# Second attention stage: the context's and the gate's products on fp16 halves, low halves split by VectorE and GpSimd

## The diff under test

The context is read in the second attention as fp16 halves that the first stage has already made and now also stores (`dram_ctx_halves`); the fp32 context is still loaded for the scores. The weights of the context's projection, of its values and of the gate are split into halves by VectorE, the gate's in iteration 0. ScalarE, having taken the two attended results out, writes their high half; VectorE writes the low half of the first (`low_first`), GpSimd that of the second (`low_both`), and the gate's products wait for both. The probabilities are transposed ahead of the products of the rows and not behind them, and VectorE normalises them ahead of adding the expert rows.

```diff
@@ first attention: SyncE's queue, and GpSimd's split of the context
-                    if inside(b):
-                        if due(b):
-                            sp.wait_ge(ctx_split, 3 * b)
+                    if 0 < b <= NB:
+                        sp.wait_ge(ctx_split, 3 * b)
+                        sp.dma_start(tile(ctx16_d, b - 1), ctx16.rearrange("p h c t -> p (h c t)")).then_inc(ctx16_st, 16)
+                    if inside(b):
                         sp.dma_start(ctxT[:, 0, :, :], ctx_tile(b)).then_inc(ctx_ld, 16)
...
+                        if due(b):
+                            pool.wait_ge(ctx16_st, 16 * b)
                         pool.tensor_copy(ctx16[:, 0, :, :], ctxT[:, 0, :, :]).then_inc(ctx_split, 1)
@@ second attention: SyncE
+            def load_halves(sp, b):
+                if inside(b):
+                    sp.dma_start(ctxh[:, b % 2, :, :, :].rearrange("p h c t -> p (h c t)"), tile(ctx16_d, b)).then_inc(ctx_ld[b % 2], 16)
+
+            def first_halves(sp):
+                for b in range(2):
+                    load_halves(sp, b)
...
                     load_ctx(sp, b + 2)
+                    load_halves(sp, b + 2)
@@ GpSimd
+                def low_both(b):
+                    if inside(b):
+                        pool.wait_ge(both_ready, 2 * b + 2)
+                        if due(b - 1):
+                            pool.wait_ge(gate_done, b - 1)
+                        pool.tensor_tensor(both16[:, b % 2, 1, DC:2 * DC, :], both[:, b % 2, 1, :, :], both16[:, b % 2, 0, DC:2 * DC, :],
+                                           ALU.subtract).then_inc(b_low, 1)
...
                 for b in range(NB + 4):
                     norm2(b - 2)
+                    low_both(b - 1)
                     for c in turn.get(b, ()):
                         scatter(*c)
@@ ScalarE
-                        act.activation(both[:, b % 2, :, :, :].rearrange("p d c t -> p (d c t)"), psum[:, 5, :], ACT.Copy).then_inc(both_ready, 1)
+                        act.activation(both[:, b % 2, :, :, :].rearrange("p d c t -> p (d c t)"), psum[:, 5, :], ACT.Copy, scale=X_SCALE).then_inc(both_ready, 1)
+                        act.wait_ge(both_ready, 2 * b + 1)
+                        if due(b - 1):
+                            act.wait_ge(gate_done, b - 1)
+                        act.activation(both16[:, b % 2, 0, :, :].rearrange("p c t -> p (c t)"), both[:, b % 2, :, :, :].rearrange("p d c t -> p (d c t)"),
+                                       ACT.Copy).then_inc(both_ready, 1)
...
                     gate(b - 1)
+                    pT_out(b)
                     x2T_out(b - 2)
                     rows_out(b + 1)
-                    pT_out(b)
                     normalise_x(b + 2)
@@ TensorE
-                        project(ms, ctxT[:, b % 2, :, :], 0).then_inc(ts_done, 1)
+                        for o in range(DC):
+                            for k, (c, px, pw) in enumerate(parts):
+                                i = pe.matmul(psum[:, 0, o * P:(o + 1) * P], ms16[:, pw, c, o * P:(o + 1) * P], ctxh[:, p, px, c, :],
+                                              start=(k == 0), stop=(k == len(parts) - 1))
+                        i.then_inc(ts_done, 1)
...
-                        project_v(wvs, ctxT[:, b % 2, :, :], 2).then_inc(vs_done, 1)
+                        for k, (c, px, pw) in enumerate(parts):
+                            i = pe.matmul(psum[:, 2, 0:D + 1], ctxh[:, p, px, c, :], wvs16[:, pw, c, :], start=(k == 0), stop=(k == len(parts) - 1))
+                        i.then_inc(vs_done, 1)
...
-                        pe.wait_ge(both_ready, b + 1)
+                        pe.wait_ge(b_low, 2 * b + 2)
+                        if b == 0:
+                            pe.wait_ge(w_split, 10)
                         if due(b):
                             pe.wait_ge(x3_ready, b)
+                        parts = [(c, px, pw) for c in range(2 * DC) for px, pw in ((0, 0), (0, 1), (1, 0))]
                         for o in range(DC):
-                            for c in range(2 * DC):
-                                i = pe.matmul(psum[:, 6, o * P:(o + 1) * P], wg[:, c, o * P:(o + 1) * P], both[:, b % 2, c // DC, c % DC, :],
-                                              start=(c == 0), stop=(c == 2 * DC - 1))
+                            for k, (c, px, pw) in enumerate(parts):
+                                i = pe.matmul(psum[:, 6, o * P:(o + 1) * P], wg16[:, pw, c, o * P:(o + 1) * P], both16[:, b % 2, px, c, :],
+                                              start=(k == 0), stop=(k == len(parts) - 1))
...
                     gate(b - 1)
+                    transpose_p(b)
                     transpose_x3(b - 2)
                     from_rows(b + 1)
-                    transpose_p(b)
@@ VectorE
+                def low_first(b):
+                    if inside(b):
+                        dve.wait_ge(both_ready, 2 * b + 2)
+                        if due(b - 1):
+                            dve.wait_ge(gate_done, b - 1)
+                        dve.tensor_tensor(both16[:, b % 2, 1, 0:DC, :], both[:, b % 2, 0, :, :], both16[:, b % 2, 0, 0:DC, :],
+                                          ALU.subtract).then_inc(b_low, 1)
+
+                def split_gate():
+                    dve.tensor_scalar(wg16[:, 0, :, :], wg[:, :, :], W_SCALE, None, ALU.mult).then_inc(w_split, 1)
+                    dve.wait_ge(w_split, 9)
+                    dve.scalar_tensor_tensor(out=wg16[:, 1, :, :], in0=wg[:, :, :], scalar=W_SCALE, in1=wg16[:, 0, :, :],
                                              op0=ALU.mult, op1=ALU.subtract).then_inc(w_split, 1)
...
                     softmax(b)
+                    if b == 0:
+                        split_gate()
+                    low_first(b - 1)
                     low_rows(b + 1)
                     g = last_of(b - 3)
+                    normalise(b)
                     add_experts(b + 2)
-                    normalise(b)
```

More of the change, by code:

```diff
@@ L99, in build @@
         ys_d = dram("expert_rows0", (BLOCKS0 * P, D))
+        ctx16_d = nc.dram_tensor("dram_ctx_halves", (T, 2 * D), F16, kind="Internal").ap()
         ids = [dram_ids("ids0", SPARE0 + P, 2), dram_ids("ids1", SPARE1, 2)]
@@ L345, in first_attention @@
             kv_high, kv_low, ctx_split = psem("kv_high"), psem("kv_low"), psem("ctx_split")
+            ctx16_st = sem("ctx16_st")
             x1_st, xs_st, stage_ld = load_sems("x1_st"), load_sems("xs_st"), load_sems("stage_ld")
@@ L498, in a_sync @@
                 sp.wait_ge(s_const, 64)
+                sp.wait_ge(ctx16_st, 16 * NB)
                 for p in range(2):
@@ L1547, in b_pe, with b_sync @@
                     down(j - 1)
-            def b_sync(sp, first_rows):
+            def b_sync(sp, first_rows, first_halves):
                 def transpose_x(j):
@@ L1590, in b_sync @@
                         first_rows(sp)
+                first_halves(sp)
                 for p in range(2):
@@ L1620, in second_attention @@
             x16 = sa("x16", [P, 2, 2, DC, P], F16)
+            ctxh = sa("ctxh", [P, 2, 2, DC, P], F16)
+            ms16, wvs16 = sa("ms16", [P, 2, DC, D], F16), sa("wvs16", [P, 2, DC, D + 1], F16)
             w_split, x_high, x_low = psem("c_wsplit"), psem("c_xhigh"), psem("c_xlow")
@@ L1635, in second_attention @@
             both = sa("both", [P, 2, 2, DC, P])
+            late = region(SHARED + WEIGHTS + STAGED, 41 * 1024)
+            both16 = late("c_both16", [P, 2, 2, 2 * DC, P], F16)
+            wg16 = late("c_wg16", [P, 2, 2 * DC, D], F16)
+            b_low = psem("c_blow")
             th = sa("th", [P, 2, DC, P])
@@ L1650, in second_attention @@
             xs_st, scat = load_sems("c_xs_st"), [sem(f"c_scat{i}") for i in range(NS)]
-            x2_steps, x2_ready, n1_stat, n1_rstd, xn_ready, xt_done, xnT_ready = (psem(f"c_{n}") for n in (
-                "x2s", "x2", "n1stat", "n1rstd", "xn", "xt", "xnT"))
+            x2_steps, x2_ready, n1_rstd, xn_ready, xt_done, xnT_ready = (psem(f"c_{n}") for n in (
+                "x2s", "x2", "n1rstd", "xn", "xt", "xnT"))
             ts_done, tc_done, ts_out, tc_out, vs_done, vc_done, vs_ready, vc_ready = (psem(f"c_{n}") for n in (
@@ L1767, in norm1 @@
                         p = b % 2
-                        pool.wait_ge(n1_stat, b + 1)
+                        pool.wait_ge(x2_steps, 3 * b + 3)
                         if due(b - 1):
@@ L1861, in ctx_out @@
                 def ctx_out(b):
-                    turned_out(b, 0, tsT, ts_done, ts_out, SC)
+                    turned_out(b, 0, tsT, ts_done, ts_out, SC / (CTX_SCALE * M_SCALE))
                 def rows_out(b):
@@ L1896, in gate @@
                         for c in range(DC):
-                            i = act.activation(th[:, b % 2, c, :], psum[:, 6, c * P:(c + 1) * P], ACT.Tanh, bias=bg[:, c:c + 1], scale=0.5)
```

(49 more changed lines are left out.)

## What the kernel has to compute

```python
Q_char, Q_sub = _linear(char_emb, Wq_c, bq_c), _linear(subword_emb, Wq_s, bq_s)   # char: rows, subword: context
K_sub, V_sub = _linear(subword_emb, Wk_s, bk_s), _linear(subword_emb, Wv_s, bv_s)
K_char, V_char = _linear(char_emb, Wk_c, bk_c), _linear(char_emb, Wv_c, bv_c)
char2sub = softmax(Q_char @ K_sub.T * scale) @ V_sub
sub2char = softmax(Q_sub @ K_char.T * scale) @ V_char
gate = sigmoid(concat([char2sub, sub2char]) @ Wg.T + bg)
x = x + gate * char2sub + (1 - gate) * sub2char
```

## Baseline

| | us |
|---|---|
| median of 3 runs | 1407.54 |
| lowest, highest | 1401.09, 1409.43 |
| the profiled execution, its time | 1408.28 |
| its span | 1406.0 |
| busy over the span: TensorE, VectorE, ScalarE, GpSimd | 1321.4, 874.1, 833.5, 749.9 |
| busy from 860 to 940 us, inside the second attention (80 us): TensorE, VectorE, ScalarE, GpSimd | 78.72, 69.05, 52.20, 64.06 |

### Profiler output for the unedited kernel

One profiled execution on the slowest core, in us unless ns is written; L12 is line 12 of the kernel. 1 busy time (PEld: TensorE's weight loads), 2 busy tenths in 40 slices (PEclk: granted clock), 3 DMA queues, 4 the chain that ended last, 5 costly groups with the idle time before them and its releaser, 6 DMA issues.

```text
span 1406.0 us, 38441 instructions
## 1 busy us (share of the span) xinstructions
PE 1321.4 (94%) x13285; PEld 1067.6 (76%) x13285; DVE 874.1 (62%) x2398; ACT 833.5 (59%) x1948; POOL 749.9 (53%) x1035
## 2 busy tenths in 40 slices
PE   5999999998899999999998899999986999999997
PEld 4777777776566666666665899999973999999996
DVE  5888888988533232323232688888874666666664
ACT  4788888886354555555552666666643555555543
POOL 6458888786633333333331557888855344444323
PEclk9999999999799999999999999999996999999999
DMA  4345435443299999999997233333313556654541
GB/s 129 100 125 139 111 104 125 113 118 67 55 170 172 204 176 171 175 172 173 176 169 146 80 92 92 94 102 97 95 58 74 146 151 149 148 141 126 141 124 54
DMA packets 299964, 177.61 MB, mean 126 GB/s; under 512 B 232094, under 2 KB 278400, under 8 KB 299780
## 3 DMA queue, kind: packets, MB, share of 16 engines
q1 hardware_dynamic: 278196, 140.44, 45.5%
q0 software_dynamic: 18608, 32.21, 9.2%
q10 hardware_dynamic: 2976, 2.52, 0.6%
HBM read 93.44 MB, written 31.97 MB: 89 GB/s over the span
## 4 chain that ended last, share of the span: by engine, by line
PE 66%; ACT 9%; DMA 7%; DVE 7%; issue 5%; POOL 3%; SPq 2%; ACTq 0%; DVEq 0%; POOLq 0%
PE psum L2500 15%; PE psum L1541 10%; PE psum L1521 9%; PE psum L2517 7%; DMA b_hT<-b_h 4%; PE psum L2042 4%; PE psum L2032 2%; PE psum L1952 2%; PE psum L1958 2%; PE psum L866 2%; PE psum L1991 1%; DVE mx L1088 1%; PE psum L1997 1%; ACT pT L726 1%; ACT qeo L680 1%
## 5 line engine op out<-in xcount | busy, mean ns | idle before, releaser
L2500 PE MATMUL psum<-d_xT,d_w 128*128 128x256 f16 (+1 forms) x2304 | 221.5, 255 | 0.0
L1436 DVE SCALAR_TENSOR_TENSOR b_h<-b_hid,b_h 128x1024 f16<-128x1024 f32 x71 | 87.0, 1225 | 212.7 <-ACT b_h L1471 212.7
L2500 PEld LDWEIGHTS psum<-d_xT,d_w 128*128 128x128 f16 x2304 | 198.5, 98 | 18.8
L1541 PE MATMUL psum<-arena,b_hT 128*128 x1704 | 198.2, 273 | 6.6 <-DMA b_hT<-b_h 6.4
L1541 PEld LDWEIGHTS psum<-arena,b_hT 128*128 128x128 f16 x1704 | 165.5, 98 | 44.5 <-issue 12.7
L1521 PE MATMUL psum<-arena,b_xT 128*128 x852 | 195.5, 379 | 3.6 <-issue 2.4
L1346 POOL DMA_INDIRECT b_xg<-dram_normed,b_gi x71 | 69.6, 980 | 207.4 <-issue 116.3
L2588 ACT ACTIVATE d_sg<-psum 128x256 f32<-128x256 f32 (+1 forms) x192 | 67.1, 349 | 149.5 <-PE psum L2500 149.4
L1521 PEld LDWEIGHTS psum<-arena,b_xT 128*128 128x128 f16 x852 | 83.1, 98 | 93.5 <-issue 8.4
L2654 DVE SCALAR_TENSOR_TENSOR d_hf<-psum,d_sg 128x256 f32<-128x256 f32 (+1 forms) x192 | 71.6, 379 | 91.7 <-ACT d_sg L2588 84.0
L1464 ACT ACTIVATE b_hid<-psum 128x512 f32<-128x512 f32 x142 | 83.4, 597 | 68.2 <-PE psum L1521 65.5
(11 more groups left out here) (340 smaller groups left out, 3034.3 us busy)
## 6 DMA issues: line engine op xcount, KB each, us to landing
d_wst<-in_L_w SPq DMA_DIRECT2D x64, 384.0 KB
stage<-in_L_w SPq DMA_DIRECT2D x32, 512.0 KB, 4.6
dram_expert_rows<-b_ys SPq DMA_DIRECT2D x71, 128.0 KB
ctxT<-in_ctxT SPq DMA_DIRECT2D x64, 128.0 KB
dram_normed<-xn SPq DMA_DIRECT2D x64, 128.0 KB
x<-in_x SPq DMA_DIRECT2D x32, 128.0 KB, 4.8
dram_x<-xnew SPq DMA_DIRECT2D x32, 128.0 KB, 5.3
c_x<-dram_x SPq DMA_DIRECT2D x32, 128.0 KB, 3.4
```

The costliest lines, as they stand in the source:

```text
L1436: dve.scalar_tensor_tensor(out=h16[:, p, 1, :], in0=hid[:, p, :], scalar=H_SCALE, in1=h16[:, p, 0, :], op0=ALU.mult, op1=ALU.subtract).the ...
L1541: i = pe.matmul(psum[:, 6 + p, 0:D], hT[:, p, ph_, c, :], weights(e, 2 + c // 4, pw, (c % 4) * D, D), start=(n == 0), stop=(n == len(terms ...
L2500: i = pe.matmul(psum[:, q, m * n:(m + 1) * n], w16[:, fc % RING, pw, col:col + P], xT[:, p, px, c, at:at + n], start=(k == 0), stop=(k == ...
```

## A guess before measuring

GpSimd was to bound blocks with two scatters at 8.97 us: +12 us, less 1 to 2 in the first seven blocks, plus 2 for the gate's weight split, given as about +11: 1418 us, 1394 to 1432 in 8 of 10 cases.

## On the chip

Run time went up by 1.7%.

| | us |
|---|---|
| median after | 1429.66 (1427.05 to 1431.73) |
| median before, with the runs beside these | 1406.98 |
| ratio | 1.0167, 95% interval 1.0148 to 1.0185: slower, by less than 2% |
| the profiled execution after: its time, its span | 1436.47, 1434.7 |
| busy over the span: TensorE, VectorE, ScalarE, GpSimd | 1305.2, 895.3, 843.9, 769.6 |

A forecast was written before the change was run, and what follows sets the result against it.

The forecast's parts named there:

- this operation and its price: Second attention stage: GpSimd gets one more operation per block, of a shape taking 0.67 us in the first stage.
- TensorE's price for the gate on halves: Second attention stage: the gate's products cost TensorE 1.34 us a block on fp16 halves against 1.78 on fp32.
- a gain of 1 to 2 us ahead of these: First seven blocks, before two scatters fall on each: limited by a ring of 8.2 us, they give back 1 to 2 us.
- 2 us for splitting the gate's weights: Block 0 of the second attention: splitting the gate's weights costs about 2 us, once.
- The sum of GpSimd's work: Blocks with two scatters, about 22 of 32: GpSimd needs 8.97 us, 0.55 above 8.42, +12 us.
- the forecast's rival: GpSimd's operations, stretched by VectorE's traffic, shrink; VectorE sets the pace at about 8 us a block: 1397 us; no separate chance.
- The ring in the first blocks: First seven blocks: residual, GpSimd's norm, low half, gate, products behind it, back, residual take 8.2 us, giving back 1 to 2.
- the mean of 8.42: Second attention stage: block time before the change that GpSimd's forecast 8.97 us was compared with, 0.55 above it.
- the saved products: Second attention stage: context's projection, values and gate on halves save TensorE 0.86 us per block.
- wait of 0.39 for the turned probabilities: Second attention stage: turning probabilities earlier hides ScalarE's 0.39 us step and about 0.05 of handover per block.

## Afterwards

### Why the prediction was right in its cause and wrong in its size

- **Main cause, as forecast.** The kernel got 1.67% slower because GpSimd, which had hardly any room, was given one more operation per block, the low half of the second attended result (664 ns). With that operation left out the kernel took 0.9995 of the time of before, and with VectorE making that half it took 1.0004. The forecast named this operation and its price rightly (0.67 us), and TensorE's price for the gate on halves too (1.34 us; from its start to the next products it is 1.35).
- **The steps that failed: TensorE's waits at no price, and the last blocks left out.** The forecast was +11 us, the measured +1.67% is about 23. It priced what the operation adds to GpSimd's work where two scatters fall on a block (0.55 us times 22, +12), a gain of 1 to 2 us ahead of these, and 2 us for splitting the gate's weights. These terms add up to 12 or 13, not to the 11 that it gives. Measured, the blocks with scatters lost 15.5 us, of which 5 are the clock's, those ahead of them lost 1.2 where a gain was forecast, and the last three lost 5.2 where nothing was. The next points take these one by one.
- **The sum of GpSimd's work was priced a little too high.** An operation of the same shape at the same place in the old kernel, with nothing hanging on it, cost 0.43 us in each of 23 blocks, 10 us in all (ratio 1.0069). The forecast had 0.55 a block. One of GpSimd's other operations got shorter in it (the second of the first norm's three, 659 to 567 ns on average from 860 to 1020 us), as the forecast's rival said; why it did is not shown.
- **What was missed first: the clock.** The forecast let TensorE's waits be free. In the blocks with scatters TensorE waited 1.99 to 2.27 us for the low half six times, and at four of them the granted clock fell from 1.00 to 0.50 (2.4 to 1.2 GHz). In one of the four the gate's 24 products took 2.61 us in place of 1.51; in all four the block became 1.3 us longer. With products that nobody reads in place of most of the wait the clock stayed at 1.00 and the same 23 blocks lost 10.5 us in place of 15.5: 5 us are the clock's. The Trainium skill, TensorE: Matmul & The Clock Gate, section "What's actually happening", has the same two states, 1.2 GHz when idle and 2.4 when busy; the trace agrees, with 0.50 and 1.00 of full speed.
- **What was missed second: the last blocks.** In the last three blocks, where rows and context need no more work, a block was short before (6.96 and 6.42 us for the last two) and is now longer (9.67 and 8.01), as TensorE waits 3.33 and 2.87 us for GpSimd's low half ahead of their gates. With 0.9 us in the first of the three, at whose end the clock was down too (the gate's products took 2.11 us in place of 1.51), that is +5.2 us. With that low half left out they took 24.2 us against 23.5 before and 28.7 after. An operation of GpSimd at the same place that nobody waits for cost nothing there (23.3), so this part is the wait and not the sum. The wait is not the norm's place alone: with the low half ahead of the second norm the three still took 28.5 us, and the gate's last wait was then for VectorE's low half. Which step of these blocks could be moved to win them back was not tried.
- **The ring in the first blocks.** The low half stands in a ring of dependences: residual, second norm on GpSimd, low half, gate, the products behind it, back, residual. It was put at 8.2 us a block with a gain of 1 to 2 us over the blocks without scatters. It was 8.31, and the old kernel's blocks there were 8.28 and not the mean of 8.42 that the forecast compared with: no gain. That the ring was the limit there is shown by putting the low half ahead of the norm: 8.05 us on average for four of these blocks. In the whole kernel that move brought nothing that can be told (ratio 1.0161): GpSimd's sum stayed, four blocks took 36.1 us in place of 37.0.
- **The split of the gate's weights** was put at 2 us. Its two operations took 1.9 us of VectorE, and the time from first gather to first gate grew by 2.4 us. With the gate back on fp32 and no split it grew by 0.75, so not all of the 2.4 is the split's. The first gate-to-gate distance, 9.02 us against 8.06, does not belong to the split: with the split kept and the low half ahead of the norm it was 7.95.
- **The account**, in the profiled executions: 15.5 us in the 23 blocks with scatters (10.5 of them for GpSimd's sum, 5 for the clock), 5.2 in the last three, 1.2 in the first five, 2.4 ahead of them: 24.3. Another 3.1 lie in the stages ahead, together 27.4 of the 28.2 us between the two executions. The medians are only 22.7 apart, so that the 24.3 comes close to them is in part luck; how often the clock fell in this stage in the other executions is not known, only their mean granted clock, 0.967 to 0.972 over the span.
- **The chances.** Slower by over 1% was given 0.39 and within 1% 0.46. A price for the clock behind TensorE's waits and for the last blocks (5 us each, as measured) would have put the forecast near 23 us, and slower by over 1% ahead of the rest. The upper end of the range, 1432 us, held, though by terms that the forecast had not counted.
- **Why the saved products brought nothing.** With the gate back on fp32 and only the context's products on halves and the earlier transposes kept, the kernel took 1.0017 (0.9994 to 1.004) of the time of before. TensorE had 0.42 us less of products a block in this and no wait of 0.39 for the turned probabilities, and the blocks without scatters did get shorter (7.60 us against 8.28), but those with scatters took 194.8 us in both. GpSimd is nearly full there: before the change it waited for others 3.8 us in 160. What is read from the traces alone: in one block of four, in which VectorE has the router's group to do ahead of the residual, GpSimd waits up to 1.6 us for the residual's statistics and can't make it up. No kernel was run that moves this group work, so how much of the 194.8 it holds stays open.

The Trainium skill, GPSIMD Engine Reference, section 4.1 "Engine selection", advises VectorE for work on elements and puts GpSimd at about twice its time for two inputs. Here the same operation took 664 ns on GpSimd and 424 on VectorE, 1.6 times; but the ratio is not what decided: VectorE had room for the operation though by busy time it was the fuller of the two (145 of 160 us with it), and GpSimd had not.

### What to carry to other kernels

Two engines can be full at once. Before work is moved off the one that the chain of waits names, add up the other engines' time with the gaps between their own operations: GpSimd, 80% busy (129 of 160 us) and with 3.8 us of waits for others, had no room for 0.67 us a block. And price a new wait of TensorE twice, once as time and once by the clock that may fall behind it; an operation that another engine waits for also costs at the end of the stage, where the queues run empty.

### What the hardware showed

In the blocks with scatters the clock fell to half at four of six waits of 1.99 to 2.27 us, in a stretch in which TensorE was otherwise busy (8.00 of 10 us from 916 to 926), and at none of the other waits for the low half, 0.94 to 1.38 us. What tells the four from the other two is not shown. Six products in place of the wait, 1.46 us of work, kept it at 1.00; the 23 blocks took 5 us less, and the kernel about 4.5 us less by the ratios (1.0167 and 1.0135, whose intervals overlap). Gathers and scatters of 128 rows hold GpSimd for 1.02 to 1.05 us on average and 0.3 us of its own gap between two of them: with the 0.16 us ahead of each pair, four of these are 5.0 of its 8.64 us a block.
